# Two key groups in each attention step, two steps in one output bank, and expert weights stored with their biases

## The chip, the cores and the metric

The kernel runs on one core of a Trainium2 chip. A core has five engines that run side by side, each through its own list of instructions in order: TensorE (PE, with its weight loads, PEld), VectorE (DVE), ScalarE (ACT), GpSimd (POOL) and SyncE (SP, which issues most of the transfers). They meet at semaphores. The metric is device microseconds of one execution, median of three runs.

## The reference

Sixteen sequences of 512 tokens, 128 wide, go through a layer norm; attention and a mixture of experts work on the result side by side, and both are added to the input.

```python
xn = _layernorm(x, axis=-1)
# attention: 16 heads of width 8, 4 key/value groups
q = (x @ w_q).reshape(B, S, 16, 8); k = (x @ w_k).reshape(B, S, 4, 8); v = ...   # x here is xn
q, k = rope(rms_norm(q)), rope(rms_norm(k))
scores = tanh(einsum('bqhd,bkhd->bhqk', q, repeat(k, 4)) / sqrt(8) / 50) * 50
probs = softmax(where(causal, scores, -inf))
attn = einsum('bhqk,bkhd->bqhd', probs, repeat(v, 4)).reshape(B, S, 128) @ w_o
# experts: 8, each 128 -> 512 -> 128; every token takes its two best
top_v, top_i = top_k(xn @ Wr.T + br, 2); w = softmax(top_v)
o_e = relu(xn @ W1[e].T + b1[e]) @ W2[e].T + b2[e]
ffn = layer_norm(xn + sum_j w_j * o_{top_i[j]}) * gamma + beta
return x + attn + ffn
```

## The kernel before

**Attention.** A batch is one sequence. It is worked in four steps g = 0 to 3, one for each key group with its four heads; a step computes the scores of four heads (five score blocks of 1024 columns, `scores`, L668), ScalarE's tanh (L594) and exponential (L602, two a step), the causal mask on GpSimd (`mask`, L541), and one step later the product with V (`pv`, L683). Q and K are split into bf16 parts of which eight terms stand in 64 rows, so that two heads fill the 128 rows of an operand: even heads lie in rows 0 to 63, odd heads in rows 64 to 127. As both heads of such a pair use the same key group, each key group must be had in both halves; `k_rows` therefore keeps a fifth K row (group 0 again), and two transpose items of eight (`k_transpose`, L734) with a copy each (`take_k`, L1005) make a `kT` of four planes.

**The output of a step.** `v_aug` holds for each key group 32 columns: eight of V, a one that sums the probabilities, and zeros. `pv` writes for head h the partitions 32h to 32h + 31 of the bank `ps_y`. After each step `take_y` copies the bank to `y_raw` (L1021, VectorE); an item `y_transpose` (four transposes, L691) puts it into one of two banks `ps_misc`, and `normalise_y` divides by the sums (L1028, L1030) into `y_tok`. After four of them `y_tok` is transposed and multiplied with `w_out`.

**Experts.** Tokens are sorted by expert through indirect transfers: GpSimd scatters rows (`scatter`, L564) into a zeroed buffer `rows_in` in DRAM, in three parts of 4, 8 and 4 sequences; 149 tiles of 128 rows are worked as `slot` items; GpSimd scatters each result to `rows_out` (L572). For a tile SP issues five transfers (`load_rows` L438, `load_w1` L447 and L448, `load_w2` L453 and L455): the rows, W1, b1, W2, and b2 spread over all partitions. W1 is used by TensorE (L816), b1 by ScalarE's activation (L628), W2 by TensorE (L804), b2 by VectorE (L1138). Rings: four tiles of W1, W2 and b2, eight of b1, nine of rows. Before SP loads W1 again it waits until TensorE has made the hidden layer of four tiles ago (`hid_full`, L445).

**What sets the order.** `make_order` writes one list `ORDER` of items, and each engine runs through its own part of every item in that order. `attention_step(b, g)` gives the items of a step; the slots are spread over the steps 7 to 57, two to five a step, and routing items are put in at even places by the length of the step's list. All small TensorE outputs (`MISC`) share the two banks `ps_misc`: item n waits until VectorE, or ScalarE, has emptied item n - 2 (`fill`, `drain`). The steps g = 3 hold the K and Q transposes of the next batch, g = 0 its QKV products, g = 1 and 2 its norms and splits on VectorE. A step's number below is 4b + g.

**The start.** SP loads x and ten weight transfers; the first `qkv` waits for all ten. Then SP writes zeros to `rows_in` (18 transfers from a zeroed part of `probs`), which ScalarE waits for before it uses that part, in step 1.

## Time and profile before

| | us |
|---|---|
| median of 3 runs (lowest, highest) | 970.51 (968.54, 971.29) |
| the profiled execution | 966.75 |
| its span, first to last instruction | 965.0 |
| TensorE busy | 789.5 (82%) |
| VectorE busy | 741.5 (77%) |
| ScalarE busy | 759.0 (79%) |
| GpSimd busy | 474.8 (49%) |
| 16 transfer engines busy with SP's queue | 47.3% |

The shares are means over stretches with different limits: the start, up to about 45 us; the first scatters, up to 126 us; slots and attention side by side, up to 886 us, in which GpSimd has the second part's scatters from 200 to 345 us; and the end, in which the last outputs are finished. The granted clock of TensorE is given as a share: 1.00 is 2.4 GHz and 0.50 is 1.2 GHz, and a value between is the mean of a stretch that has both.

### The profile page before, as it was taken

Reading aid. Unit: us, or ns where it says so; the run is one execution under the profiler, and the core shown is the slowest. Engines: PE = TensorE matmul, PEld = TensorE weight load, DVE = VectorE, ACT = ScalarE, POOL = GpSimd, SP = SyncE. Lnnn points to the kernel's source line nnn. Section 1 sums busy time; section 2 is a strip of 40 time slices with the busy share of each in tenths; the row PEclk is TensorE's granted clock in tenths of the full one; section 3 lists DMA queues with packets and bytes.
Section 4 is the critical chain, followed back from the end, with each engine's and each line's share of the span. In section 5 each row is a group of like instructions: output and inputs, shape, how many; then the busy total and the mean of one; then the engine's idle time right before and its main releaser. Section 6 shows DMA issues by size and latency. Waiting matters only on the chain.

```text
span 965.0 us, 22282 instructions
## 1 busy us (share of the span) xinstructions
PE 789.5 (82%) x7280; PEld 548.7 (57%) x7280; DVE 741.5 (77%) x2195; ACT 759.0 (79%) x1068; POOL 474.8 (49%) x623
## 2 busy tenths in 40 slices
PE   3557599888889689988899899989999898885773
PEld 3414266665666566756576666667676675663221
DVE  6798878878487586866968688695858779779686
ACT  3279678779788598767989898799988888687890
POOL 1047834368888853433656576464543444334230
PEclk9668799999999799989999999999999999998875
DMA  7901144345666665444666757766566677660221
GB/s 208 406 28 37 35 126 115 108 129 140 172 159 157 152 177 159 137 137 118 168 194 193 199 146 196 184 169 181 164 177 202 192 208 216 184 176 9 66 66 44
DMA packets 146402, 145.55 MB, mean 151 GB/s; under 512 B 38176, under 2 KB 101408, under 8 KB 146288
## 3 DMA queue, kind: packets, MB, share of 16 engines
q1 hardware_dynamic: 137424, 125.90, 47.3%
q0 software_dynamic: 8864, 18.24, 5.3%
q8 instruction: 59, 0.97, 0.4%
q14 instruction: 55, 0.45, 0.2%
HBM read 110.95 MB, written 33.11 MB: 149 GB/s over the span
## 4 chain that ended last, share of the span: by engine, by line
PE 30%; DVE 29%; POOL 15%; ACT 10%; issue 8%; SPq 4%; DMA 3%; DVEq 0%
POOL rows_in L564 9%; PE ps_y L683 6%; PE ps_hid L816 6%; PE ps_misc L804 5%; ACT probs L594 4%; POOL probs L541 4%; ACT probs L602 3%; PE ps_score L668 3%; PE ps_misc L691 2%; POOL rows_out L572 2%; ACT hT L628 2%; PE ps_misc L743 2%; DVE xn_half L1191 2%; DVE xn_half L1186 2%; PE ps_misc L798 2%
## 5 line engine op out<-in xcount | busy, mean ns | idle before, releaser
L594 ACT ACTIVATE probs<-ps_score 128x1024 f32<-128x1024 f32 x320 | 325.4, 1055 | 61.9 <-PE ps_score L668 60.6
L541 POOL TENSOR_SCALAR_AFFINE_SELECT probs<-probs 128x512 f32<-128x512 f32 (+1 forms) x320 | 184.9, 602 | 274.6 <-ACT probs L602 274.2
L602 ACT ACTIVATE probs<-probs 128x2048 f32<-128x2048 f32 (+1 forms) x128 | 302.6, 2364 | 1.5
L628 ACT ACTIVATE hT<-ps_hid,b_t 128x128 f32<-128x128 f32 x596 | 173.3, 396 | 100.9 <-PE ps_hid L816 100.7
L572 POOL DMA_INDIRECT rows_out<-o_row,xs x149 | 151.9, 1020 | 146.9 <-DVE o_row L1142 118.1
L683 PE MATMUL ps_y<-probs,v_aug 128*32 128x512 f32 (+3 forms) x2048 | 181.1, 475 | 23.0 <-POOL probs L541 23.0
L816 PE MATMUL ps_hid<-xsT,w_t 128*128 128x128 f32 x1192 | 166.5, 285 | 9.9 <-DMA b_t<-in_b1t 4.6
L804 PE MATMUL ps_misc<-w_t,hT 128*128 128x128 f32 x1192 | 164.8, 284 | 2.2 <-DVE o_row L1138 2.2
L816 PEld LDWEIGHTS ps_hid<-xsT,w_t 128*128 128x128 f32 x1192 | 152.2, 200 | 13.6 <-DMA b_t<-in_b1t 7.7
L804 PEld LDWEIGHTS ps_misc<-w_t,hT 128*128 128x128 f32 x1192 | 157.2, 204 | 3.2 <-DVE o_row L1138 2.8
L668 PE MATMUL ps_score<-qT,kT 64*128 64x512 bf16 (+3 forms) x1024 | 118.0, 312 | 37.8 <-ACT probs L594 33.7
L564 POOL DMA_INDIRECT rows_in<-xn_half,slot_i x128 | 132.2, 1033 | 32.1 <-issue 30.4
L683 PEld LDWEIGHTS ps_y<-probs,v_aug 128*32 128x32 f32 x2048 | 55.8, 114 | 87.0 <-issue 42.8
L668 PEld LDWEIGHTS ps_score<-qT,kT 64*128 64x128 bf16 x1024 | 35.0, 95 | 118.9 <-ACT probs L594 59.3
L1134 DVE COPY xsT<-ps_misc 128x128 f32<-128x128 f32 x149 | 42.6, 286 | 71.2 <-PE ps_misc L804 69.7
L1021 DVE COPY y_raw<-ps_y 128x512 f32<-128x512 f32 x64 | 44.1, 689 | 39.6 <-PE ps_y L683 38.5
L798 PE MATMUL ps_misc<-ident,xs 128*128 128x128 f32 x149 | 49.7, 334 | 22.9 <-DVE o_row L1138 7.6
L1011 DVE COPY qT<-ps_misc 128x1024 bf16<-128x1024 bf16 x64 | 44.1, 689 | 30.8 <-PE ps_misc L743 30.1
L691 PE MATMUL ps_misc<-ident,y_raw 128*128 128x128 f32 x256 | 43.1, 295 | 18.6 <-DVE y_raw L1021 14.6
L798 PEld LDWEIGHTS ps_misc<-ident,xs 128*128 128x128 f32 x149 | 21.1, 142 | 62.2 <-issue 30.5
L1142 DVE TENSOR_TENSOR o_row<-o_row,xs 128x128 f32<-128x128 f32 x149 | 50.0, 335 | 5.2
L691 PEld LDWEIGHTS ps_misc<-ident,y_raw 128*128 128x128 f32 x256 | 30.5, 149 | 27.7 <-DVE y_raw L1021 17.4
(124 smaller groups left out, 932.3 us busy)
## 6 DMA issues: line engine op xcount, KB each, us to landing
w_t<-in_w1t SPq DMA_DIRECT2D x149, 256.0 KB
w_t<-in_w2t SPq DMA_DIRECT2D x149, 256.0 KB
rows_in<-probs SPq DMA_DIRECT2D x18, 580.5 KB, 8.4
xs<-rows_in SPq DMA_DIRECT2D x149, 64.5 KB, 3.0
b_t<-in_b SPq DMA_DIRECT2D x149, 64.0 KB
space<-rows_out SPq DMA_DIRECT2D x16, 512.0 KB, 5.1
x_res<-in_x SPq DMA_DIRECT2D x16, 256.0 KB, 3.7
out<-xn_half SPq DMA_DIRECT2D x16, 256.0 KB, 3.2
```

Of the source, the lines that this page charges most:

```text
L541: nc.gpsimd.affine_select(out=part, in_=part, compare_op=ALU.is_ge, fill=0.0, base=0, pattern=[[0, n] for n in part.shape[1:-1]] + [[1, P] ...
L564: pool.indirect_dma_start(rows_in[h], bass.IndirectOffsetOnAxis(ap=slot_i[:, j, t:t + 1], axis=0), xn_half[:, t % XT, :], None).then_inc(s ...
L572: pool.indirect_dma_start(rows_out[tile_part(m)], bass.IndirectOffsetOnAxis(ap=xs[m % X_RING][:, D:DW].bitcast(i32), axis=0), o_row[m % O_ ...
L594: nc.scalar.activation(probs[g % 2][:, k * SLOT:(k + 1) * SLOT], ps_score[(SLOTS * g + k) % 2][:, :], ACT.Tanh, scale=1.0 / (CAP * HD ** 0 ...
L602: nc.scalar.activation(v, v, ACT.Exp, scale=CAP).then_inc(exp_done, 1)
L628: last = nc.scalar.activation(hT[m % T_RING][:, c * P:(c + 1) * P], ps_hid[:, c * P:(c + 1) * P], ACT.Relu, bias=b1_t[m % B_RING][:, c:c + 1])
L668: last = nc.tensor.matmul(dst[:, at:at + cols], kT[par][rows, (g - head % 2) % KV, i * P:(i + 1) * P], qT[par][rows, head // 2, i * P:SEQ] ...
L683: last = nc.tensor.matmul(ps_y[32 * h:32 * h + 32, i * P:SEQ], v_aug[b % 2][:, i, g, :], probs[g % 2][:, at:at + SEQ - P * i], start=(i == ...
L691: last = nc.tensor.transpose(bank[:, t * P:(t + 1) * P], part(t), ident[:, :])
L798: last = nc.tensor.transpose(bank[:, 0:P], xs[s % X_RING][:, 0:D], ident[:, :])
L804: last = nc.tensor.matmul(bank[:, P:2 * P], hT[m % T_RING][:, c * P:(c + 1) * P], w2_t[m % W_RING][:, c * P:(c + 1) * P], start=(c == 0 an ...
L816: last = nc.tensor.matmul(ps_hid[:, c * P:(c + 1) * P], w1_t[m % W_RING][:, c * P:(c + 1) * P], xsT[m % T_RING][:, :], start=(c == 0), sto ...
```

## The change

**Heads.** A step no longer takes the four heads of one key group, but two heads each of two groups: steps 0 and 2 of a batch take groups 0 and 1, steps 1 and 3 take groups 2 and 3. Heads of even place then use the one group and heads of odd place the other, so that each half of the rows needs two groups only. `k_rows` loses its fifth row and its three copies a batch, one of two `k_transpose` items and one of two copies to `kT` go. The columns of `w_q` are put in the new order by four GpSimd copies at the start (from a staging place in `probs`), and the rows of `w_out` by eight transfers of 16 rows; the first `qkv` waits for the four copies, these for all 17 weight transfers.

**Order.** In the list of a step the second K item of g = 3 and the y items of g = 0 and g = 2 are gone; those of g = 1 and g = 3 stay in their places. Routing items shift by a place where a list became shorter: in step 27 `top` stood ahead of the y item and now stands behind it.

**Output bank.** In `v_aug` a group's nine columns stand in the first or the second half of the 32, by the step's parity, with zeros beside. Two steps add into the same bank; `take_y`, `y_transpose` and `normalise_y` run once for two steps, the last over twice as many columns. `take_qkv` writes `v_aug` in two copies.

**Weights.** At the start four transfers, DRAM to DRAM, write two tables: for each expert W1 with b1 (516 columns), and W2 with b2 spread over all rows (640 columns). A tile then needs one transfer for W1 and one for W2. As b1 now lies in the ring of W1, SP waits for ScalarE (`hid_free`) before it loads W1 again.

```diff
@@ attention_step @@
-             s(3), ("split", b + 1, 2), "slot", ("y_transpose", b, 0), ("pv", b, 1, 0), s(4), "slot", ("split", b + 1, 3),
+             s(3), ("split", b + 1, 2), "slot", ("pv", b, 1, 0), s(4), "slot", ("split", b + 1, 3),
@@ sync: start, tables, loads @@
-                    weights(((w_qkv[:, 0:HEADS * HD], w_q), (w_qkv[:, HEADS * HD:QK], w_k), (w_qkv[:, QK:QKV], w_v)))
+                    weights(((w_q_rows, w_q), (w_qkv[:, HEADS * HD:QK], w_k), (w_qkv[:, QK:QKV], w_v)))
...
+                    heads = w_o.rearrange("(p a s v d) c -> s v a p d c", p=2, a=2, s=2, v=2)
+                    weights([(w_out[2 * HD * n:2 * HD * (n + 1), :], heads[n // 4, n // 2 % 2, n % 2]) for n in range(HEADS // 2)])
...
+            def tables():
+                both = w1_b1.rearrange("p (e c) -> p e c", e=E)
+                sp.dma_start(both[:, :, 0:F], w1t.rearrange("p (e c) -> p e c", e=E)).then_inc(w1_b1_made, 16)
+                sp.dma_start(both[:, :, F:F + FC], b1t.rearrange("p (e c) -> p e c", e=E)).then_inc(w1_b1_made, 16)
+                both = w2_b2.rearrange("p (e c) -> p e c", e=E)
+                sp.dma_start(both[:, :, 0:F], w2t.rearrange("p (e c) d -> p e (c d)", e=E)).then_inc(w2_b2_made, 16)
+                sp.dma_start(both[:, :, F:F + D], b2.unsqueeze(0).broadcast_to([P, E, D])).then_inc(w2_b2_made, 16)
...
                 if n >= W_RING:
-                    sp.wait_ge(hid_full, n - W_RING + 1)
+                    sp.wait_ge(hid_free, n - W_RING + 1)
...
-                sp.dma_start(w1_t[n % W_RING][:, :], w1t[:, bass.ds(e * F, F)]).then_inc(w1_loaded[n % W_RING], 16)
-                sp.dma_start(b1_t[n % B_RING][:, :], b1t[:, bass.ds(e * FC, FC)]).then_inc(w1_loaded[n % W_RING], 16)
+                sp.dma_start(w1_t[n % W_RING][:, :], w1_b1[:, bass.ds(e * c, c)]).then_inc(w1_loaded[n % W_RING], 16)
...
-                sp.dma_start(w2_t[n % W_RING][:, :].rearrange("p (k d) -> p k d", d=D),
-                             w2t[:, bass.ds(e * FC, FC), :]).then_inc(w2_loaded[n % W_RING], 16)
-                sp.dma_start(b2_t[n % W_RING][:, :], b2[bass.ds(e, 1), :].broadcast_to([P, D])).then_inc(w2_loaded[n % W_RING], 16)
+                sp.dma_start(w2_t[n % W_RING][:, :], w2_b2[:, bass.ds(e * c, c)]).then_inc(w2_loaded[n % W_RING], 16)
@@ gpsimd: start @@
+            pool.wait_ge(w_loaded, 16 * W_LOADS)
+            for s in range(2):
+                for p in range(2):
+                    at = (2 * s + p) * REP * HD
+                    nc.gpsimd.tensor_copy(w_qkv[:, at:at + REP * HD].rearrange("k (v a d) -> k v a d", v=2, a=2),
+                                          w_q_rows.rearrange("k (p a s v d) -> k p s v a d", p=2, a=2, s=2, v=2)[:, p, s])\
+                        .then_inc(w_ordered, 1)
@@ tensor @@
-                    last = nc.tensor.matmul(dst[:, at:at + cols], kT[par][rows, (g - head % 2) % KV, i * P:(i + 1) * P],
+                    last = nc.tensor.matmul(dst[:, at:at + cols], kT[par][rows, g % 2, i * P:(i + 1) * P],
...
-                    if n >= 1:
-                        pe.wait_ge(y_free, n)
+                    if g % 2 == 0 and n >= 2:
+                        pe.wait_ge(y_free, n // 2)
...
-                        last = nc.tensor.matmul(ps_y[32 * h:32 * h + 32, i * P:SEQ], v_aug[b % 2][:, i, g, :],
-                                                probs[g % 2][:, at:at + SEQ - P * i], start=(i == 0), stop=(i == T - 1),
+                        last = nc.tensor.matmul(ps_y[32 * h:32 * h + 32, i * P:SEQ], v_aug[b % 2][:, i, g % 2, h % 2, :],
+                                                probs[g % 2][:, at:at + SEQ - P * i], start=(i == 0 and g % 2 == 0), stop=(i == T - 1 and g % 2 == 1),
@@ vector @@
-                    for g0, g1 in ((0, KV), (KV, KV + 1)):
-                        V.tensor_copy(k_rows[:, :, g0:g1, n:TERMS:3, :],
...
-                    if a[2] == 1:
+                    if a[2] == 1 and a[1] % 2 == 1:
                         take_y(a[0], a[1])
```

On TensorE, in step 31 (b = 7, g = 3), these rows stood between the step's first slot and its second; `k_rows` are the K transposes, `q_rows` those of Q, `xs` opens a slot:

```order
L734 MATMUL ps_misc1<-ident_b,k_rows 128x128 x8
L668 MATMUL ps_score1<-qT1,kT1 128x256 x4
L734 MATMUL ps_misc0<-ident_b,k_rows 128x128 x8
L743 MATMUL ps_misc1<-ident_b,q_rows 128x128 x8
L668 MATMUL ps_score0<-qT1,kT1 128x512 x2
L691 MATMUL ps_misc0<-ident,y_raw1 128x128 x4
L743 MATMUL ps_misc1<-ident_b,q_rows 128x128 x8
L798 MATMUL ps_misc0<-ident,xs3 128x128
```

and now these:

```order
L761 MATMUL ps_misc0<-ident_b,k_rows 128x128 x8
L695 MATMUL ps_score1<-qT1,kT1 128x256 x4
L770 MATMUL ps_misc1<-ident_b,q_rows 128x128 x8
L695 MATMUL ps_score0<-qT1,kT1 128x512 x2
L718 MATMUL ps_misc0<-ident,y_raw0 128x128 x4
L770 MATMUL ps_misc1<-ident_b,q_rows 128x128 x8
L825 MATMUL ps_misc0<-ident,xs3 128x128
```

One K item is gone; the y item keeps its place, and is that of the batch's first two steps.

On VectorE, the same step from its K copies to the copy of the output bank, before:

```order
L1005 COPY kT0<-ps_misc1 128x1024
L1005 COPY kT0<-ps_misc0 128x1024
L1011 COPY qT0<-ps_misc1 128x8x128
L1028 RECIPROCAL den1<-ps_misc0 128x16
L1030 TENSOR_TENSOR y_tok<-ps_misc0,den1 128x4x32
...
L1011 COPY qT0<-ps_misc1 128x8x128
L1021 COPY y_raw0<-ps_y 128x512
L914 TENSOR_SCALAR xn<-x_res,mv,rstd 128x128 x4
```

and now:

```order
L1033 COPY kT0<-ps_misc0 128x1024
L1039 COPY qT0<-ps_misc1 128x8x128
L1056 RECIPROCAL den0<-ps_misc0 128x32
L1059 TENSOR_TENSOR y_tok<-ps_misc0,den0 128x4x64
...
L1039 COPY qT0<-ps_misc1 128x8x128
L941 TENSOR_SCALAR xn<-x_res,mv,rstd 128x128 x4
```

One copy to `kT` and the copy of `ps_y` at the step's end are gone; the normalisation has twice the columns.

On SP, one tile in the slot stage, before (`TENSOR_LOAD` reads the tile's expert into a register, `ISA` works on registers; `w_b` are the two tables):

```order
L438 DMA xs<-rows_in 128x129
L446 TENSOR_LOAD tile_e
L446 ISA x2
L447 ISA
L447 DMA w_t<-in_w1t 128x512
L448 ISA
L448 DMA b_t<-in_b1t 128x4
L452 TENSOR_LOAD tile_e
L452 ISA x2
L453 ISA
L453 DMA w_t<-in_w2t 128x512
L455 ISA
```

and now:

```order
L451 DMA xs<-rows_in 128x129
L462 TENSOR_LOAD tile_e
L462 ISA x2
L464 ISA
L464 DMA w_t<-w_b 128x516
L468 TENSOR_LOAD tile_e
L468 ISA x2
L470 ISA
L470 DMA w_t<-w_b 128x640
```

Two transfers and what sets up their registers are gone (before, the transfer of b2, L455, follows the last row shown).

## Rows read from the trace of the kernel before

**Rows 1.** Busy time by stretch: start:end, length, each engine busy (count), granted clock, DMA share, GB/s
```profile
45.00:126.00 81.00, 51.83 (x441) 23.86 (x441) 69.98 (x225) 62.10 (x48) 52.24 (x66) 0.77 0.14 49
200.00:345.00 145.00, 121.36 (x1114) 86.13 (x1118) 100.10 (x283) 117.24 (x175) 116.82 (x142) 0.94 0.60 152
345.00:886.00 541.00, 484.76 (x4593) 353.04 (x4585) 416.56 (x1218) 461.66 (x711) 262.00 (x336) 0.97 0.61 171
```

**Rows 2.** Chain of waits from 200 to 345 us, shares of the stretch by line
```profile
by line: POOL rows_in L564 40.1%; POOL probs L541 16.9%; issue 16.0%; POOL rows_out L572 15.8%; DMA rows_in<-xn_half,slot_i 4.1%; DMA b_t<-in_b1t 1.7%; PE ps_hid L816 0.8%; ACT hT L628 0.8%; PE ps_y L683 0.7%; PE ps_misc L804 0.6%; PE ps_mi
```

**Rows 3.** Busy time, three attention steps one after the other, columns as in rows 1
```profile
511.00:524.60 13.60, 12.73 (x122) 9.59 (x121) 12.42 (x35) 13.20 (x24) 9.61 (x11) 1.00 0.74 225
524.60:535.90 11.30, 7.49 (x73) 4.82 (x76) 10.71 (x34) 11.22 (x16) 8.53 (x10) 1.00 0.70 183
535.90:554.20 18.30, 18.11 (x199) 13.92 (x192) 10.54 (x28) 13.55 (x24) 8.60 (x11) 1.00 0.73 205
```

**Rows 4.** Pieces of the chain: start, length (us), what; K transposes, copies to kT
```profile
126.80 0.55 PE ps_misc L734 x8
128.26 0.69 DVE kT L1005
...
361.13 0.57 PE ps_misc L734 x8
...
652.81 0.45 PE ps_misc L734 x8
...
830.57 0.59 DVE kT L1005
```

**Rows 5.** Pieces of the chain: y copies, reciprocals and one transpose of y
```profile
138.50 0.60 DVE y_raw L1021
...
154.74 0.18 DVE den L1028
...
554.86 0.45 PE ps_misc L691 x4
...
937.91 0.68 DVE y_raw L1021
...
943.86 0.18 DVE den L1028
```

**Rows 6.** Groups by line: engine, operation, tiles, shapes, count | busy us, mean ns | idle before
```profile
L1030 DVE TENSOR_TENSOR y_tok<-ps_misc,den 128x128 f32<-128x128 f32 x64 | 18.7, 292 | 2.2
L1112 DVE TENSOR_TENSOR space<-ps_misc,space 128x256 f32<-128x256 f32 (+1 forms) x3 | 1.5, 508 | 0.3 <-PE ps_misc L789 0.3
L931 DVE COPY v_aug<-ps_misc 128x64 f32<-128x64 f32 x32 | 6.9, 215 | 0.0
```

**Rows 7.** Timeline of TensorE at two long waits (idle time before it, and what ended it)
```profile
69.01 1.11 PE L691 MATMUL ps_misc<-ident,y_raw 128*128 128x128 f32 x4 [5.33 <-DVE y_raw L1021]
...
427.39 0.47 PE L798 MATMUL ps_misc<-ident,xs 128*128 128x128 f32 x1 [4.09 <-DVE y_tok L1030]
```

**Rows 8.** Busy time behind the second of these waits, columns as in rows 1
```profile
426.60:433.40 6.80, 6.01 (x29) 4.12 (x30) 2.08 (x8) 1.14 (x4) 0.98 (x1) 0.50 0.40 118
```

**Rows 9.** Timeline of SP's issues late in the span: start us, length us, what
```profile
719.00 0.43 SPq L438 DMA_DIRECT2D xs<-rows_in  x1
720.19 0.33 SPq L447 DMA_DIRECT2D w_t<-in_w1t  x1
720.70 0.33 SPq L448 DMA_DIRECT2D b_t<-in_b1t  x1
...
755.47 0.50 SPq L438 DMA_DIRECT2D xs<-rows_in  x1
```

**Rows 10.** Waits of SP: who for whom, us in total, times, longest us
```profile
SPq L446 <- PE ps_hid L816: 1.1, 5, 0.2
```

**Rows 11.** A piece of the chain at the start
```profile
7.43 5.30 DMA gb<-in_beta
```

**Rows 12.** Timeline of ScalarE behind the zeroing of the row buffers
```profile
51.76 1.94 ACT L594 ACTIVATE probs<-ps_score 128x1024 f32<-128x1024 f32 x2 [0.61 <-DMA rows_in<-probs]
```

More of the change, by code:

```diff
@@ L39 @@
 LEAD = X_RING // 2
-W_RING, B_RING = 4, 8
+W_RING = 4
 X_LOADS = 4
 PICK_RING = 3
-W_LOADS = 10
+W_LOADS = 17
+V_AT = 16
 MISC_RING = 2
@@ L71, in opening @@
             out += [("x_norm", k + 2)]
-    return out + [("k_transpose", 0, 0), ("k_transpose", 0, 1)] + [("q_transpose", 0, t) for t in range(T)]
+    return out + [("k_transpose", 0)] + [("q_transpose", 0, t) for t in range(T)]
 def router_extras():
@@ L218, in build_program @@
         u = xn_half[:, :, 0:D]
-        w1_t = [sb(f"w1_t{i}", [P, F]) for i in range(W_RING)]
-        w2_t = [sb(f"w2_t{i}", [P, F]) for i in range(W_RING)]
+        w1_t = [sb(f"w1_t{i}", [P, F + FC]) for i in range(W_RING)]
+        w2_t = [sb(f"w2_t{i}", [P, F + D]) for i in range(W_RING)]
         w_qkv = sb("w_qkv", [P, QKV])
@@ L224, in build_program @@
         br_sb = sb("br_sb", [P, E])
-        b1_t = [sb(f"b1_t{i}", [P, FC]) for i in range(B_RING)]
-        b2_t = [sb(f"b2_t{i}", [P, D]) for i in range(W_RING)]
         gb = sb("gb", [P, 2, D])
@@ L490, in finish @@
                              u[:, region(c):region(c) + T, :]).then_inc(out_stored[c % XB], 16)
+            tables()
             for part, *a in ORDER:
@@ L650, in _ @@
         def _(pe):
-            pe.wait_ge(consts_made, 12)
+            pe.wait_ge(consts_made, 14)
             def scores(b, g, k):
@@ L727, in k_transpose @@
             def k_transpose(item):
-                _, b, which = item
-                pe.wait_ge(rows_ready, b * 9 + 9)
+                b = item[1]
+                pe.wait_ge(rows_ready, b * 6 + 6)
                 bank = fill(pe, item)[:, :].bitcast(bf16)
@@ L930, in take_qkv @@
                               bank[:, :, 0:QK]).then_inc(qk_ready, 1)
-                V.tensor_copy(v_aug[b % 2][:, 2 * half:2 * half + 2, :, 0:HD],
-                              bank[:, :, QK:QKV].rearrange("p u (g d) -> p u g d", g=KV)).then_inc(free, 1)
+                for p in range(2):
+                    at, own = QK + 2 * HD * p, V_AT * p
+                    last = V.tensor_copy(v_aug[b % 2][:, 2 * half:2 * half + 2, p, :, own:own + HD],
+                                         bank[:, :, at:at + 2 * HD].rearrange("p u (a d) -> p u a d", a=2))
+                last.then_inc(free, 1)
             def qk_square(b):
@@ L1001, in take_k @@
             def take_k(item):
-                _, b, which = item
+                b = item[1]
                 bank, free = drain(dve, item)
-                V.tensor_copy(kT[b % 2][:, 2 * which:2 * which + 2, :],
+                V.tensor_copy(kT[b % 2][:, :, :],
                               bank[:, :].bitcast(bf16).rearrange("p (u c) -> p u c", u=2)).then_inc(free, 1)
@@ L1020, in take_y @@
                 dve.wait_ge(pv_done, b * 4 + (g + 1))
-                V.tensor_copy(y_raw[g % 2][:, :], ps_y[:, :]).then_inc(y_free, 1)
+                V.tensor_copy(y_raw[g // 2][:, :], ps_y[:, :]).then_inc(y_free, 1)
             def normalise_y(item):
-                _, b, g = item
+                _, b, s = item
                 bank, free = drain(dve, item)
-                bank = bank[:, :].rearrange("p (th c) -> p th c", c=32)
-                V.reciprocal(den[g % 2][:, :], bank[:, :, HD]).then_inc(den_ready, 1)
-                dve.wait_ge(den_ready, b * 4 + (g + 1))
-                V.tensor_tensor(
-                    y_tok[:, :, g * REP * HD:(g + 1) * REP * HD].rearrange("p t (h d) -> p t h d", d=HD),
-                    bank[:, :, 0:HD].rearrange("p (t h) d -> p t h d", t=T),
-                    den[g % 2][:, :].rearrange("p (t h) -> p t h", t=T).unsqueeze(3).broadcast_to([P, T, REP, HD]),
-                    ALU.mult).then_inc(free, 1)
+                bank = bank[:, :].rearrange("p (n c) -> p n c", c=V_AT)
+                V.reciprocal(den[s][:, :], bank[:, :, HD]).then_inc(den_ready, 1)
+                dve.wait_ge(den_ready, b * 2 + (s + 1))
+                half = slice(s * HEADS * HD // 2, (s + 1) * HEADS * HD // 2)
+                V.tensor_tensor(y_tok[:, :, half].rearrange("p t (n d) -> p t n d", d=HD),
+                                bank[:, :, 0:HD].rearrange("p (t n) d -> p t n d", t=T),
+                                den[s][:, :].rearrange("p (t n) -> p t n", t=T).unsqueeze(3).broadcast_to([P, T, 2 * REP, HD]),
+                                ALU.mult).then_inc(free, 1)
             def add_out(item):
@@ L1137, in slot @@
                         dve.wait_ge(o_stored[m % O_RING], 16 * (m // O_RING))
-                    last = V.tensor_tensor(o_row[m % O_RING][:, :], bank[:, P:2 * P], b2_t[m % W_RING][:, :], ALU.add)
+                    last = V.tensor_tensor(o_row[m % O_RING][:, :], bank[:, P:2 * P], w2_t[m % W_RING][:, F:F + D], ALU.add)
                 last.then_inc(free, 1)
```

62 lines of the change are left out of this document (36 added, 26 removed).

## The prediction

> **What bounds the kernel now.** I read first the busy time of the engines by stretches of the span [rows 1], then the chain of waits by line in the stretch where GpSimd is nearly always busy [rows 2], then single attention steps [rows 3], and last the pieces of the chain that the change removes [rows 4, 5]. No engine bounds the whole; the stretches have different limits, and only some of them are touched.
>
> From 200 to 345 us GpSimd works 116.82 of 145.00 us, and the chain there is its scatters, masks and row stores, 40.1 + 16.9 + 15.8% with 16.0% of issue between them [rows 1, 2]. The change takes nothing from GpSimd after the start. TensorE and VectorE can get faster there and the time stays: I count nothing for these 145 us.
>
> From 345 to 886 us ScalarE works 461.66 of 541.00 us, TensorE 484.76, VectorE 416.56 [rows 1]. Here a light step and a heavy one take turns. The light step at 524.60 takes 11.30 us with ScalarE busy for 11.22; TensorE has 7.49 us of work in it. Such a step cannot become shorter by anything in this change. The heavy step at 535.90, in which the transposes of K and Q for the next batch stand (g = 3), takes 18.30 us with TensorE busy 18.11 and ScalarE 13.55 [rows 3]. So work that goes out of the steps with g = 3 and g = 1 is time, up to the distance to ScalarE (4.7 us here), and work that goes out of the light ones is mostly not. The three changed things must therefore be sorted by the step in which they stood.
>
> **K transposes.** One item of eight transposes and one copy to kT go out of each batch, both in the step with g = 3. On the chain both items of a batch follow each other in six batches, the first at 126.80, the last at 652.81; between the two stands a score block that remains, so what goes is the second item alone, 0.57 us at 361.13, 0.45 to 0.57 in all [rows 4]: 6 x 0.5 = 3.0. Eight copies to kT of about 0.6 are on the chain from 128.26 to 830.57; one of a batch's two goes, so 4 x 0.6 = 2.4 [rows 4]. Together **-5.4**. What is late next is the first Q transpose, which follows at once in the order. At 535.90 ScalarE still has 4.7 us of slack, so I count this in full.
>
> **Copies of the output bank.** A copy of ps_y is now made after the steps g = 1 and g = 3 of the keys alone. The copy of pv(b, 0) stood in the step g = 1 and that of pv(b, 2) in g = 3; both go, and the two that stay stand in the light steps. On the chain eight copies of the kind that goes are to be found, from 138.50 to 937.91, 0.60 to 0.69 each [rows 5]: 8 x 0.65 = **-5.2**. The matmul that follows an even step no longer waits for such a copy, but that wait is not on the chain anyway.
>
> **Transposes and normalisation of y.** Two of four items of a batch go, those in g = 0 and g = 2, the light steps. Of 23 normalisations on the chain, from 154.74 to 943.86, five are of that kind; I place each by its step. They carry 5 x 0.5 (0.18 for the reciprocal as the chain has it, 0.29 for the multiply), and two of them a transpose item of 0.45 more, as at 554.86: 3.4 us [rows 5, 6]. The other 18 stay and become longer: the multiply works on 256 columns, not 128, and the nearest row for 256 columns out of PSUM is 508 ns against 292 [rows 6]. That is at least nothing and at most a doubling (+0.5 with the reciprocal); I take +0.22, the row of the right size, and 18 x 0.22 = 4.0. Sum **+0.6**: this part of the edit, which looks like the largest, gives nothing, because it stood in the cover of ScalarE.
>
> **Small copies on VectorE.** Three copies of the fifth K row go per batch, and each of two v_aug copies (215 ns, [rows 6]) becomes two of half the size, +0 to +0.22 each. All are of a few dozen columns; I set the three that go against the two that come. **0**, with +-1.
>
> **A new place.** In one batch the y item stood behind the routing step `top`, and TensorE waited 4.09 us for the bank that this item held; it then worked at a granted clock of 0.50 for 6.8 us [rows 7, 8]. In the new order the item stands ahead of `top`. The next Q transpose waits for `top` instead, but a slot and a pv block can go ahead of it. Between 0 and -4.1; I take **-2**.
>
> **SP's queue and the tables.** A tile costs SP five transfers now, three afterwards. Ten tiles from 719.00 to 755.47 take 36.47 us, 4.05 a tile, with SP issuing nearly without a pause; an issue costs 0.51 from start to start (720.19 to 720.70) [rows 9]. Two fewer are 1.02 a tile, 10 us for these ten if SP alone held them. But they lie in the stretch in which ScalarE fills the light steps, and I can see room only in the heavy ones: **-2**, with 0 and -10 as ends. The load of W1 now waits until ScalarE has read its biases, not until TensorE has read the weights. Behind that wait stand W2 of the tile and the next rows. SP's whole wait there is 1.1 us now [rows 10]; the load is used three tiles later, so a few tenths are covered.
> The Trainium skill, "DMA: Bandwidth & Descriptors", section "Issuing engines are not separate DMA queues", holds that the time to initiate a DMA is usually small beside the DMA itself; by it the issue saving would be 0 and the gain 2 us smaller. The ten tiles above disagree in that SP has hardly a pause there, and agree in that no engine is seen to be idle for it for long.
>
> **The opening.** The first qkv is released by the last weight transfer, issued at 7.43 and landed 5.30 later [rows 11]. Seven more issues at 0.5 us each put the last of them near 11. It carries 16 rows, not 128, so it may land sooner after its issue: between +0 and +3.7 for qkv. Four GpSimd copies of 32 columns stand before it; their nearest row is VectorE's copy of 64 (0.22, [rows 6]), so 0.9, with 0 and 1.8 as ends. That is +0 to +5.5 at the start; I take +3. Against it stand one K item and three small copies less before the first scores, about -1. The zeroing goes out of the same queue and is late by the seven issues too, 3.7 us; ScalarE waits for it at 51.76 [rows 12], so by then it is some 3.5 us behind whatever the opening does. Then TensorE's wait of 5.33 us for y_raw at 69.01, in the first step with g = 2, is gone with its item [rows 7]. GpSimd, which bounds what follows, starts its masks on what ScalarE delivers behind this. Together **0**, with -4 to +4. The tables' 4.7 MB run behind the zeros, while the DMA share from 45 to 126 us is 0.14 [rows 1]: hidden.
>
> **Sum**: -5.4 - 5.2 + 0.6 + 0 - 2 - 2 + 0 = -14.0. The profiled execution took 966.75 us (span 965.0) and would take 952.8; it lies 3.8 below the median of the runs, 970.51, and I predict for the median 970.5 - 14 = **956.5 us**. With the ends of the unknown terms (the opening 4 either way, the new place 2, y 3, the small copies 1, which will not all fall on one side) this case reaches from 950 to 964.
>
> **The rivals.**
> *SP was the bound late.* From 719 to 755 us SP issues without a pause [rows 9]. If these ten tiles lose 1.02 us each in full, the time is 956.5 - 8 = 948, and with the opening's good end 944. For it: nothing else in the trace keeps so steady a period there. Against: the light steps are full on ScalarE.
> *Nothing is gained.* The heavy steps shrink, but TensorE and VectorE lie so close in them that the other one takes over, the remaining y items become twice as long, and the opening costs 4: -5.4 x 1/3 - 5.2 x 1/3 + 3 + 4 = +3.5 with no help from SP and the new place, and -0.5 if the opening costs nothing: 970 to 974. For it: in the step at 511 us or so both are near 12.5 of 13.6 [rows 3]; against: in the one at 535.90 VectorE works 10.54 of 18.30, so TensorE's gain is free there.
> *The clock falls more often: slower.* After the wait of 4.09 us TensorE ran at 0.50 of its clock, 1.2 instead of 2.4 GHz, for 6.8 us; where TensorE bounds, such a stretch costs half its length, 3.4 us [rows 8]. The light steps lose a y item of some 0.5 us out of TensorE's 7.49 [rows 3]. If that lets the clock fall ahead of the step g = 3, once in each of the nine batches between 345 and 886 us, it costs 9 x 3.4 = 31 and the time is 956.5 + 31 = 987; from five falls on the gain is gone. Against: the step at 524.60 has TensorE busy for only two thirds, and it and the heavy one behind it keep 1.00 [rows 3].
> The Trainium skill, "TensorE: Matmul & The Clock Gate", section "HAM oscillation — how this bites in real kernels", tells of kernels that lose the clock at every gap between bursts of matmuls. The trace agrees for waits of about 4 us, not for the light steps as they are.
>
> **How the numbers follow.** Forecast 0.57; SP 0.16; nothing gained 0.18; clock 0.09. A measurement of this kernel tells about 0.3%, 2.9 us, from no change. The first two are faster: 0.73. Of the third nearly all is within 0.3%: 0.17. The fourth, and a rest of the third, is slower: 0.10. The range must leave out no more than 0.2: it goes from 943, the good end of the SP case, to 972, the middle of the third; above lie the clock and half of the third, 0.18.
>
> **What would show it.** Right: the steps with g = 3 shorter by 1 us or more with TensorE still full, light steps at 11.2 as before, 200 to 345 us as long as before, the first qkv 2 to 4 us later, SP idle between tiles from 700 us on. Wrong: heavy steps unchanged with VectorE in TensorE's place (nothing gained); heavy steps that begin at a clock of 0.5 where they had 1.0 (clock); SP waiting long for ScalarE's hidden layer, or a first slot later than now by over 4 us.

## The result, and the profile after

| | before | after |
|---|---|---|
| median of four runs each, us | 970.34 | **943.06** (940.56 to 945.75) |
| ratio, with its 95% interval | | 0.9733 [0.9702, 0.9763] |
| profiled execution, us | 966.75 (span 965.0) | 945.75 (span 944.0) |
| TensorE, VectorE, ScalarE, GpSimd busy, us | 789.5, 741.5, 759.0, 474.8 | 767.2, 707.9, 758.0, 470.8 |

The change gives 27 us, where 14 were forecast; the time lies on the lower edge of the range (943), inside it by less than the measurement can tell. The direction was right, the size half of what came. The two profiled executions differ by 21.0 us only: that of before (966.75) lies below its timed runs (968.54 and more), that of after is the slowest of its four.

**Where it went, by stretches.** Busy time of the kernel after in the stretches that answer to [rows 1], columns as there. The two ends at 349 and 867 us stand at the same place of the program as 345 and 886 before.

```profile
45.00:126.00 81.00, 50.06 (x403) 21.67 (x405) 65.85 (x213) 62.91 (x48) 51.66 (x66) 0.71 0.40 123
200.00:349.00 149.00, 119.95 (x1070) 84.96 (x1074) 95.02 (x268) 116.36 (x172) 118.72 (x145) 0.91 0.52 148
349.00:867.00 518.00, 469.71 (x4445) 341.90 (x4435) 398.96 (x1138) 461.33 (x711) 258.68 (x336) 0.97 0.61 179
```

The stretch that GpSimd fills did not get shorter; in this execution it is 4 us longer. Nearly all of the gain lies in the third stretch, 541 to 518 us; 15 of these 23 us lie in its nine steps g = 3 (23 to 55). ScalarE's work there is the same (461.66 and 461.33). TensorE's and VectorE's fell by 15 and 18 us, and ScalarE now works 89% of the time instead of 85.

**Single steps.** The same three steps as in [rows 3], in the kernel after:

```profile
507.20:520.90 13.70, 12.34 (x116) 9.00 (x115) 12.65 (x34) 13.30 (x24) 10.02 (x11) 1.00 0.61 164
520.90:532.10 11.20, 10.28 (x102) 7.25 (x101) 10.40 (x30) 11.17 (x16) 8.47 (x10) 1.00 0.79 240
532.10:547.50 15.40, 14.98 (x163) 11.36 (x159) 9.25 (x26) 13.49 (x24) 8.43 (x11) 1.00 0.80 235
```

The heavy step (g = 3) shrank from 18.3 to 15.4 us, by 3 us, and not by the 0.57 us of a K item and the 0.65 of a copy [rows 4, 5]. TensorE is still full in it. The light step in front of it (g = 2) is as long as before, since ScalarE fills it, but TensorE does 10.28 us of work in it where it did 7.49. Work has moved from the heavy step into the light one. What let it move stands in TensorE's timeline. First the kernel before, from 529 us, still inside its light step (start, length, what, and in brackets the idle time before it and who ended it):

```profile
529.31 1.06 PE L683 MATMUL ps_y<-probs,v_aug 128*32 128x512 f32 x8
530.31 0.39 PE L668 MATMUL ps_score<-qT,kT 64*128 64x128 bf16 x4
533.65 1.13 PE L707 MATMUL ps_misc<-w_out,yT 128*128 128x128 f32 x8 [2.95 <-DVE o_row L1138]
534.71 1.40 PE L683 MATMUL ps_y<-probs,v_aug 128*32 128x384 f32 x20
```

The output projection (L707) waits 2.95 us for a bank, which VectorE's instruction L1138 gives back. VectorE in the same stretch of the kernel before:

```profile
530.62 1.29 DVE L991 COPY k_rows<-part 128x384 bf16<-128x384 bf16 x2
531.83 0.55 DVE L996 COPY q_rows<-part 128x1536 bf16<-128x1536 bf16 x1
532.30 0.34 DVE L991 COPY k_rows<-part 128x384 bf16<-128x384 bf16 x2
532.56 0.55 DVE L996 COPY q_rows<-part 128x1536 bf16<-128x1536 bf16 x1
533.03 0.28 DVE L1134 COPY xsT<-ps_misc 128x128 f32<-128x128 f32 x1
533.23 0.28 DVE L1138 TENSOR_TENSOR o_row<-ps_misc,b_t 128x128 f32<-128x128 f32 x1
```

VectorE runs through the split pieces for the next batch and only then empties the slot's bank (L1134, L1138). There are two `ps_misc` banks, taken in turn. In the order slot, y item, output projection, the third takes the bank of the first. The kernel after, in the same place:

```profile
526.10 0.39 PE L695 MATMUL ps_score<-qT,kT 64*128 64x128 bf16 x4
526.42 1.16 PE L734 MATMUL ps_misc<-w_out,yT 128*128 128x128 f32 x8
527.51 1.50 PE L710 MATMUL ps_y<-probs,v_aug 128*32 128x384 f32 x24
529.75 0.33 PE L825 MATMUL ps_misc<-ident,xs 128*128 128x128 f32 x1 [0.74 <-DVE o_row L1166]
```

Without the y item the projection takes the bank of the `y_tok` item, which is long free. It and the output block go ahead at once, the wait is 0.74 us (of the slot behind them), and the step's last slot still fits into the light step.

Before, a wait of nearly 3 us ahead of the projection stands in two of the nine light steps g = 2 from step 22 to 54, in 30 and 34. Over all nine TensorE waits 10.4 us for VectorE before the change and 3.6 us after it.

**The other rows.** The wait of [rows 7] at the routing work is gone, the bank comes after 0.42 us; a later Q transpose waits 2.03 instead (TensorE, kernel after):

```profile
426.69 0.33 PE L825 MATMUL ps_misc<-ident,xs 128*128 128x128 f32 x1 [0.42 <-DVE y_tok L1059]
...
431.84 0.62 PE L770 MATMUL ps_misc<-ident_b,q_rows 128*128 128x128 bf16 x8 [2.03 <-DVE qT L1039]
```

That step (27; steps are counted through all batches, four to a batch, and reckoned from the end of one step's second exponential to that of the next) took 23.0 us and takes 19.1. The first qkv, whose last weight landed at 12.73 before [rows 11], starts at 15.02, held by GpSimd's reordering of the weights:

```profile
15.02 1.97 PE L750 MATMUL ps_misc<-w_qkv,xnT 128*128 128x192 f32 x5 [3.30 <-POOL w_qkv L551]
```

The groups that answer to [rows 6]: the multiply of y on 256 columns takes 424 ns against 292, the copies of V 179 against 215.

```profile
L1059 DVE TENSOR_TENSOR y_tok<-ps_misc,den 128x256 f32<-128x256 f32 x32 | 13.6, 424 | 1.1
L960 DVE COPY v_aug<-ps_misc 128x32 f32<-128x32 f32 x64 | 8.9, 179 | 0.0
```

SP's waits after the change (who for whom, us in total, times, longest). It now idles 231.2 us for the next rows, where before (L438 there) it did so for 104.0:

```profile
SPq L451 <- DMA rows_out<-o_row,xs: 231.2, 89, 14.0
SPq L462 <- ACT hT L655: 9.6, 8, 4.9
```

### The profile page after: what moved, and what is told of

Same layout as the page of the kernel before. It is cut to its first block, busy times and chain, and to the rows that moved or that the text cites. A ratio compares the mean times of both kernels' runs of the same rounds, so it can differ in the third digit from the quotient of the medians.

```text
span 944.0 us, 20686 instructions
## 1 busy us (share of the span) xinstructions
PE 767.2 (81%) x7024; PEld 531.7 (56%) x7024; DVE 707.9 (75%) x2067; ACT 758.0 (80%) x1068; POOL 470.8 (50%) x629
## 4 chain that ended last, share of the span: by engine, by line
PE 30%; DVE 19%; POOL 17%; ACT 15%; issue 10%; DMA 6%; SPq 4%; DVEq 0%; ACTq 0%; POOLq 0%
POOL rows_in L591 10%; PE ps_hid L843 7%; ACT probs L621 6%; PE ps_misc L831 6%; PE ps_y L710 5%; ACT probs L629 5%; POOL probs L568 4%; ACT hT L655 4%; PE ps_score L695 3%; POOL rows_out L599 3%; SPq L430 2%; PE ps_misc L718 2%; PE ps_misc L770 2%; PE ps_misc L825 2%; DMA rows_in<-xn_half,slot_i 2%
## 5 line engine op out<-in xcount | busy, mean ns | idle before, releaser
L568 POOL TENSOR_SCALAR_AFFINE_SELECT probs<-probs 128x512 f32<-128x512 f32 (+1 forms) x320 | 181.7, 593 | 255.2 <-ACT probs L629 254.6
L655 ACT ACTIVATE hT<-ps_hid,w_t 128x128 f32<-128x128 f32 x596 | 174.4, 402 | 81.0 <-PE ps_hid L843 80.4
L831 PEld LDWEIGHTS ps_misc<-w_t,hT 128*128 128x128 f32 x1192 | 159.3, 206 | 3.6 <-DVE o_row L1166 3.1
L843 PEld LDWEIGHTS ps_hid<-xsT,w_t 128*128 128x128 f32 x1192 | 153.5, 201 | 13.5 <-issue 8.8
L825 PE MATMUL ps_misc<-ident,xs 128*128 128x128 f32 x149 | 49.9, 335 | 17.8 <-DVE o_row L1166 5.2
L1170 DVE TENSOR_TENSOR o_row<-o_row,xs 128x128 f32<-128x128 f32 x149 | 55.8, 375 | 5.1
L770 PE MATMUL ps_misc<-ident_b,q_rows 128*128 128x128 bf16 x512 | 41.8, 229 | 8.2 <-DVE qT L1039 6.0
L770 PEld LDWEIGHTS ps_misc<-ident_b,q_rows 128*128 128x128 bf16 x512 | 32.5, 103 | 26.8 <-issue 10.9
L1049 DVE COPY y_raw<-ps_y 128x512 f32<-128x512 f32 x32 | 22.0, 687 | 28.7 <-PE ps_y L710 28.4
```

What stands on the lines that cost most here:

```text
L568: nc.gpsimd.affine_select(out=part, in_=part, compare_op=ALU.is_ge, fill=0.0, base=0, pattern=[[0, n] for n in part.shape[1:-1]] + [[1, P] ...
L655: last = nc.scalar.activation(hT[m % T_RING][:, c * P:(c + 1) * P], ps_hid[:, c * P:(c + 1) * P], ACT.Relu, bias=w1_t[m % W_RING][:, F + c ...
L770: last = nc.tensor.transpose(bank[:, j * P:(j + 1) * P], q_rows[:, t, 2 * j:2 * j + 2, :, :].rearrange("p h r d -> p (h r d)"), ident_b[:, :])
L825: last = nc.tensor.transpose(bank[:, 0:P], xs[s % X_RING][:, 0:D], ident[:, :])
L831: last = nc.tensor.matmul(bank[:, P:2 * P], hT[m % T_RING][:, c * P:(c + 1) * P], w2_t[m % W_RING][:, c * P:(c + 1) * P], start=(c == 0 an ...
L843: last = nc.tensor.matmul(ps_hid[:, c * P:(c + 1) * P], w1_t[m % W_RING][:, c * P:(c + 1) * P], xsT[m % T_RING][:, :], start=(c == 0), sto ...
```

## The experiments

All ratios are to the kernel before, timed on the same chip; each has an interval of about +-0.003, or 3 us, and a difference of two of them about +-4 us. Runs of one kernel spread over some 8 to 12 us (940.5 to 948.3 in the first experiment), so single executions are compared by their steps and not by their length.

### The attention alone, and the tables alone

The changed attention with the four transfers a tile of the kernel before; in `load_w1`, and likewise for W2 and b2:

```
-  sp.dma_start(w1_t[n % W_RING][:, :], w1_b1[:, bass.ds(e * c, c)]).then_inc(w1_loaded[n % W_RING], 16)
+  sp.dma_start(w1_t[n % W_RING][:, :], w1t[:, bass.ds(e * F, F)]).then_inc(w1_loaded[n % W_RING], 16)
+  sp.dma_start(b1_t[n % B_RING][:, :], b1t[:, bass.ds(e * FC, FC)]).then_inc(w1_loaded[n % W_RING], 16)
...
-  tables()
```

> The changed attention (one K item a batch, output bank copied every second step, half the y items) with the weight transfers of the kernel before: W1, b1, W2 and b2 apart, no tables. The whole change gave 970.3 - 943.1 = 27 us. Theory 'attention': the surplus over the forecast comes from the steps g = 2, where in the kernel before TensorE waited 2.9 us for a bank behind the y item (479 and 534 us) and did the last slot one step later; then nearly all is here: 944 to 950 us. Rival 'SP was the bound late': the two transfers a tile gave 10 to 13 us, and without them the time is 953 to 957 us, with the ten tiles after 700 us again about 4 us apart.

Measured: 944.81 us, 0.9747 [0.9718, 0.9776].

The kernel before with the same edit the other way round, its attention untouched:

> The kernel before with the tables alone: W1 with b1 and W2 with b2 in DRAM, two weight transfers a tile, attention as before. Theory 'attention': SP is relieved but had time, 964 to 968 us (2 to 6 us of 970). Rival 'SP was the bound late': 957 to 960 us, and the gain lies after 700 us.

Measured: 971.66 us, 1.0011 [0.9983, 1.004].

The attention gives everything, the tables nothing that can be measured. Without the tables SP still issues one tile in about 4 us, as in [rows 9] (ten tiles from 717.71 to 758.07 us), and the time is that of the whole change. In the kernel with the tables alone step 49 (at 731 us before) fell from 17.20 to 15.20 us; but others grew, step 37 from 14.54 to 16.69. In that kernel TensorE still waits for the bank in the light steps, and now and then for W1; the load that it waits for in step 37 stood in SP's queue behind one of rows, which had waited 5.0 us for its buffer:

```profile
536.48 1.83 PE L720 MATMUL ps_misc<-w_out,yT 128*128 128x128 f32 x7 [2.92 <-DVE o_row L1151]
...
580.45 1.86 PE L829 MATMUL ps_hid<-xsT,w_t 128*128 128x128 f32 x7 [2.00 <-DMA w_t<-w_b]
```

In the other one, with b1 loaded apart, TensorE waits 8.8 us in all for b1, the longest 2.7, and it is as fast as the whole change, within the interval. That those waits stood where TensorE had time is likely, but not shown.

```profile
PE ps_hid L830 <- DMA b_t<-in_b1t: 8.8, 10, 2.7
```

### Each part of the attention put back

Three kernels, each the changed one with one kind of work restored into spare tiles.

First the second K item, in the step g = 3 (eight transposes, and a copy into `k_spare`):

```
-  (s(0), s(1), "slot", ("k_transpose", b + 1), s(2), "slot", ("exp", b, 3, 0),
+  (s(0), s(1), "slot", ("k_transpose", b + 1), s(2), ("k_again", b + 1), "slot", ("exp", b, 3, 0),
```

> The changed kernel with a second K item in each batch, as in the kernel before: eight transposes and a copy, into a spare tile, behind the first item and a score block. It prices the term 'K transposes' alone. As forecast: 5.4 us more, 948 to 949 us, and the steps g = 3 (15.32 us) 0.6 us longer. If the term was too small and the item costs more on VectorE's side too: 950 to 953 us. If it is hidden: 943 us.

Measured: 955.54 us, 0.9848 [0.9815, 0.988]: 11.2 us more than the change. By its trace the nine steps g = 3 from step 23 to 55 are 10.1 us longer together: step 27 by 3.3, the others by 0.5 to 1.6. The execution profiled is the fastest of six (947.95 us) and as a whole only 2.2 us longer than that of the change; its steps 12 to 21 are 5.5 us shorter. In step 27 the additional item moved the routing work, which `make_order` puts in the middle of the step's list, ahead of the y item, and the wait of [rows 7] is back:

```profile
424.72 0.48 PE L826 MATMUL ps_misc<-ident,xs 128*128 128x128 f32 x1 [4.33 <-DVE y_tok L1061]
```

So this kernel undoes two terms of the sum, the K transposes and the new place, and its time holds both.

Next the copy of the output bank after every step, with TensorE's wait for it:

```
-  if a[2] == 1 and a[1] % 2 == 1:
+  if a[2] == 1:
       take_y(a[0], a[1])
...
-  V.tensor_copy(y_raw[g // 2][:, :], ps_y[:, :]).then_inc(y_free, 1)
+  V.tensor_copy(y_raw[g // 2][:, :] if g % 2 else y_spare[:, :], ps_y[:, :]).then_inc(y_free, 1)
...
-  if g % 2 == 0 and n >= 2:
-      pe.wait_ge(y_free, n // 2)
+  if n >= 1:
+      pe.wait_ge(y_free, n)
```

> The changed kernel with the copy of the output bank made after every step again, in the even steps into a spare tile, and TensorE waiting for it before the next block as in the kernel before. It prices the term 'copies of the output bank' alone. As forecast: 5.2 us more, 948 us. If the copies were in the cover of TensorE or ScalarE: 943 to 945 us. If the wait of TensorE for the copy counts too: 950 us or more.

Measured: 947.09 us, 0.9755 [0.9725, 0.9785]: 2.1 us more, not to be told from nothing. The 32 copies are there (686 ns each), and the heavy step is as long as without them, 15.40 us, with VectorE busy for 9.68 instead of 9.25 (a group by line, and the busy time of that step):

```profile
L1050 DVE COPY y_spare<-ps_y 128x512 f32<-128x512 f32 x32 | 21.9, 686 | 10.1 <-PE ps_y L711 9.7 <-DVE qT L1040 0.3
...
525.60:541.00 15.40, 14.99 (x162) 11.36 (x159) 9.68 (x27) 13.43 (x24) 8.41 (x11) 1.00 0.75 217
```

Last the two y items, in the steps g = 0 and g = 2:

```
-  ((("normalise_x", b + 1), s(0), s(1), "slot", s(2), "slot", ("exp", b, 0, 0),
+  ((("normalise_x", b + 1), s(0), s(1), "slot", ("y_again", b - 1, 1), s(2), "slot", ("exp", b, 0, 0),
...
-  s(3), ("split", b + 1, 2), "slot", ("pv", b, 1, 0), s(4), "slot", ("split", b + 1, 3),
+  s(3), ("split", b + 1, 2), "slot", ("y_again", b, 0), ("pv", b, 1, 0), s(4), "slot", ("split", b + 1, 3),
```

> The changed kernel with the two y items that went out of each batch put back in their places (steps g = 0 and g = 2), as transposes and a normalisation of 128 columns into spare tiles; the items of 256 columns stay. As forecast, where these items stood in ScalarE's cover: 0 to 3.4 us more, 943 to 946 us. If the surplus lies here, TensorE waits ahead of the output projection again (2.9 us behind VectorE's split pieces), the steps g = 3 at 481 and 532 us go from 15.3 to about 18 us, and the whole is 8 to 14 us more, 951 to 957 us.

Measured: 956.89 us, 0.9871 [0.984, 0.9903]: 13.4 us more. TensorE's wait ahead of the output projection is back, in the same two steps:

```profile
477.70 1.13 PE L740 MATMUL ps_misc<-w_out,yT 128*128 128x128 f32 x8 [2.39 <-DVE o_row L1185]
...
531.56 1.83 PE L740 MATMUL ps_misc<-w_out,yT 128*128 128x128 f32 x7 [2.69 <-DVE o_row L1185]
```

and in the nine light steps g = 2 TensorE waits 13.5 us for VectorE, where it was 3.6 after the change. The long heavy step is back too (busy time of the light step at 522.8 and the heavy one behind it):

```profile
522.80:534.00 11.20, 7.64 (x57) 5.17 (x59) 10.02 (x31) 11.17 (x16) 8.36 (x10) 0.89 0.67 194
534.00:553.40 19.40, 18.98 (x204) 14.11 (x197) 10.74 (x28) 13.67 (x25) 8.83 (x11) 0.98 0.65 190
```

The three prices are 11.2 + 2.1 + 13.4 = 26.7 us, as much as the change gave: each was put back alone and they add up, to within the intervals, which are some 8 us for this comparison.

### The place of the y item at the routing work

```
+  if n == 27:
+      k = step.index(("top", 2))
+      step[k - 1:k + 1] = [step[k], step[k - 1]]
```

> The changed kernel with one item exchanged in one step (27): the y item stands behind the routing work again, as in the kernel before. It prices the term 'a new place' alone. TensorE should wait some 4 us there for the bank again and the step go from 19.1 to 22 or 23 us: 3 to 4 us more, 946 to 947 us. If the time of that step is lost to something else, 943 us and a step of 19 us.

Measured: 947.51 us, 0.9769 [0.9739, 0.9799]: 3.5 us more, which the times alone do not tell from nothing. TensorE waits as before, though in this execution the step itself is only 1.8 us longer than after the change (20.85):

```profile
426.95 0.48 PE L829 MATMUL ps_misc<-ident,xs 128*128 128x128 f32 x1 [4.51 <-DVE y_tok L1063]
```

### The y item of the kernel before, moved within its light step

If the wait for the bank in the light steps costs time in the heavy steps behind, moving the y item out of its way should give part of the gain with no work removed. First behind the output projection:

```
-  s(3), ("split", b + 1, 2), "slot", ("y_transpose", b, 0), ("pv", b, 1, 0), s(4), "slot", ("split", b + 1, 3),
-  ("exp", b, 2, 1), ("out_proj", b - 1), ("pv", b, 1, 1), "slot"),
+  s(3), ("split", b + 1, 2), "slot", ("pv", b, 1, 0), s(4), "slot", ("split", b + 1, 3),
+  ("exp", b, 2, 1), ("out_proj", b - 1), ("y_transpose", b, 0), ("pv", b, 1, 1), "slot"),
```

> The kernel before with one item moved in the steps g = 2: the y item of the same batch stands behind the output projection instead of ahead of the pv block; all work is still there. Theory 'attention': TensorE's waits of 2.88 and 2.95 us ahead of the output projection go, the steps g = 3 at 481.5 and 535.9 (18.3 us) lose up to 3 us each, in all 3 to 8 us: 962 to 967 us. Rival: the y item's place is of no matter since ScalarE fills these steps, 969 to 972 us; or the wait moves to the y item itself and stays as long.

Measured: 972.5 us, 1.0012 [0.999, 1.0033]. The last alternative: the wait moved to the y item itself, which now takes the slot's bank, and the output block stands behind it. The heavy steps 31 and 35 took 17.8 and 19.4 us, against 18.3 and 18.4 before. In its profiled execution this kernel was also 6.8 us behind by the end of step 22, as the next one was.

```profile
539.54 1.09 PE L691 MATMUL ps_misc<-ident,y_raw 128*128 128x128 f32 x4 [2.30 <-DVE o_row L1138]
```

Then to the end of the step, behind the output block and the last slot:

```
+  ("exp", b, 2, 1), ("out_proj", b - 1), ("pv", b, 1, 1), "slot", ("y_transpose", b, 0)),
```

> The kernel before with the y item of the step g = 2 at that step's end, behind the second pv block and the slots: neither it nor the output projection stands then where TensorE has nothing else to do while VectorE works off the split pieces. If the surplus comes from TensorE's idle time in these steps, the waits of 2.9 us go, the steps g = 3 at 481.5 and 535.9 us lose up to 3 us each and the whole takes 962 to 967 us. If it is of no matter, 969 to 972 us, as with the item between the output projection and the pv block, where the wait was still 2.22 us.

Measured: 970.78 us, 1.0011 [0.9988, 1.0034]: nothing gained as a whole, although the steps did what was expected. The light step holds 9.65 us of TensorE's work, and the heavy one takes 16.4 us instead of 18.3:

```profile
529.40:540.70 11.30, 9.65 (x95) 6.79 (x93) 10.74 (x33) 11.27 (x17) 8.69 (x10) 1.00 0.76 205
540.70:557.10 16.40, 16.11 (x173) 12.00 (x172) 10.39 (x30) 13.59 (x24) 8.44 (x11) 1.00 0.75 215
```

But at the end of step 22 the kernel was 6.5 us behind the kernel before, most of it lost in the steps 7 and 11 (3.8 and 2.3 us). In step 11 the bank that the item takes is emptied only behind VectorE's routing work, which runs until 183.9 us:

```profile
184.64 1.09 PE L691 MATMUL ps_misc<-ident,y_raw 128*128 128x128 f32 x4 [3.35 <-DVE x_res L1040]
```

So the same move from batch 7 on alone:

```
+  if g == 2 and b >= 7:
+      step.remove(("y_transpose", b, 0))
+      step.append(("y_transpose", b, 0))
```

> The kernel before with the y item of the steps g = 2 at their end, from batch 7 on (step 30) alone; up to there everything is as before. With the item at the end in all batches the steps at 31 and 35 lost 2 us each, but the run had lost 6.5 us by 366 us, most of it in the steps 7 and 11, and the time was that of before. If that is why nothing was left, this kernel keeps the gain of 4 to 5 us: 965 to 967 us. If the gain is given back later in any case, 969 to 972 us.

Measured: 964.31 us, 0.9939 [0.9911, 0.9967]. Five us are gained by the place of one item in nine light steps; in its trace the heavy steps 31 and 35 are 2.0 us shorter each than before. So the early loss, and not a later one, had eaten the gain.

### A version that goes further

The remaining y item of the heavy step moved into the next light one:

```
-  ((("normalise_x", b + 1), s(0), s(1), "slot", s(2), "slot", ("exp", b, 0, 0),
+  ((("normalise_x", b + 1), s(0), s(1), "slot", ("y_transpose", b - 1, 0), s(2), "slot", ("exp", b, 0, 0),
...
-  ("q_transpose", b + 1, 0), s(3), ("y_transpose", b, 0), ("q_transpose", b + 1, 1), "slot", ("pv", b, 2, 0),
+  ("q_transpose", b + 1, 0), s(3), ("q_transpose", b + 1, 1), "slot", ("pv", b, 2, 0),
```

> The changed kernel with one item moved: the y item of a batch's first two key groups goes from the step g = 3 into the step g = 0 of the next batch, which ScalarE fills. If TensorE alone sets the steps g = 3 (15.3 us with 14.4 to 15.0 of work), each loses its 0.5 us, 9 of them 4 to 5 us: 938 to 940 us. If the item in the light step stops TensorE as the item in g = 2 did in the kernel before, nothing is gained or some us are lost: 943 to 950 us.

Measured: **936.95 us**, 0.9662 [0.9625, 0.9698], 3.4% below the kernel before and the fastest of the study. The heavy step takes 14.3 us, all of it TensorE's work:

```profile
523.60:537.90 14.30, 14.30 (x155) 10.99 (x153) 8.03 (x24) 13.28 (x24) 8.43 (x11) 1.00 0.64 191
```

The same without the tables:

> The attention of the changed kernel with the y item in the next light step, and the weight transfers of the kernel before (four a tile, no tables). With the tables the ratio was 0.9662. If the tables bring nothing also where TensorE is relieved further, the ratio is 0.963 to 0.969 (934 to 940 us). If SP comes to bound once the steps g = 3 are shorter, 0.972 or more (944 us).

Measured: 937.67 us, 0.9675 [0.9641, 0.9708]. The tables bring nothing here either.

The same with the tables and `W_RING = 5`:

> The kernel with the y item in the next light step (936.95 us, ratio 0.9662), and five buffers for the weight tiles instead of four. With tables the load of W1 waits until ScalarE has read its biases; TensorE's waits for W1 of 1.76 and 1.69 us at 347 and 569 us in the changed kernel may come from it. If so, they go and the ratio is 0.960 to 0.964 (931 to 935 us). If they come from the DMA queue and not from the ring, the ratio stays at 0.964 to 0.969.

Measured: 940.79 us, 0.9684 [0.9652, 0.9715]. TensorE waits 1.3 us in all for the weights, and without the fifth buffer it was 1.5: the 3.9 us of the changed kernel had mostly gone with the other order, and the ring is not what they came from in a way that costs time. SP's wait for ScalarE fell from 9.1 to 5.8 us, to no effect.

## Why the prediction was right in direction and half in size

**Transposes and normalisation of y: the step that failed.** The prediction put the items that go at 3.4 us, those that stay at +4.0, and said of the whole that it "gives nothing, because it stood in the cover of ScalarE". Measured, the items that go are worth 13.4. It had read the light step in [rows 3] rightly as one that ScalarE fills, and from TensorE's 7.49 us of work in 11.30 it concluded that TensorE had time there. Of these 3.8 us of idle time 2.95 was the wait for the bank, and the heavy step behind it is TensorE's. What TensorE does not get done in the light step it does in the heavy one, nearly one for one: with the y item at the end of the step it did 2.16 us more in the light step and 2.00 less in the heavy one. So most of the price of a y item is not its own 0.5 us but the waits that its bank makes, 10 us more in the nine light steps with the items back; these waits were in the trace of before, and no term of the sum had them. The y item at the end of the step, from batch 7 on, shows the price of its place without any work removed: 5 us. What the items in g = 0 and in g = 2 cost apart was not measured. The multiply that grew was over-priced: 424 - 292 = 0.13 us each, not 0.22.

**K transposes and new place.** Forecast 5.4 + 2 = 7.4, measured 11.2 +-4, of which the place alone is 3.5 +-4 (within its 0 to 4.1, near the good end). The first was counted by its visits on the chain of waits, six items and four copies. In the trace with the item put back all nine steps g = 3 from 23 to 55 are longer, so the chain, which is one path through the trace, seems to have counted too few; by the times the difference is not clear.

**Copies of the output bank.** Forecast 5.2, measured 2.1 +-4. They are on the chain eight times, but VectorE has 6 us to spare in a heavy step. Why they are on the chain and yet cost little stays open. That this term and the one before come out right together (13.3 for 12.6) is luck as far as the medians go: one is too low, the other too high. The small copies, put at 0, had no run of their own.

**SP's queue and the tables.** Forecast 2, measured 1.4 +-4 one way and -1.1 +-2.8 the other. The Trainium skill, "DMA: Bandwidth & Descriptors", section "Issuing engines are not separate DMA queues", holds that the time to initiate a transfer is usually small beside the transfer, and by it the term would have been 0. These two runs agree with it better than with the reading of [rows 9]. SP's wait for ScalarE before W1, taken as "a few tenths", is 9.6 us in all and 4.9 at most after the change; where a fifth buffer took 3.3 us off such waits, nothing was gained.

**Opening, and the stretch of GpSimd.** Forecast 0. The first qkv came about 2 us later, as said, and at the end of step 6 the two kernels stand at 126.3 and 126.0 us. In the stretch of GpSimd the forecast was no change. The steps 12 to 21 took 147.4 us before and 152.2 after, and 150.6 to 151.8 in the other kernels with one K item and unmoved y items, so 3 to 5 us were lost there, half of it in step 12 (15.4 to 17.9). The shorter list of step 11 had moved a routing item there too, which the prediction did not count: `rank` now stands behind a slot and directly ahead of the last Q transpose. VectorE's 5 us of routing work therefore start when TensorE has done that slot, the last copy of Q comes behind them, and TensorE waits 4.1 us for it ahead of its scores, where it was 2.9. The kernel with the second K item put back has the old order in step 11 and the old wait (first the kernel after, then that one; DVEq is VectorE's queue), and its steps 12 to 21 take 146.7 us:

```profile
202.73 1.04 PE L695 MATMUL ps_score<-qT,kT 64*128 64x512 bf16 x6 [4.12 <-DVEq L1044]
...
199.61 0.61 PE L696 MATMUL ps_score<-qT,kT 64*128 64x512 bf16 x6 [2.89 <-DVEq L1046]
```

What the other half of the loss comes from stays open.

**The rivals.** SP as the late bound came closest by its number (944 to 948) and is wrong by its mechanism: SP relieved alone gives nothing. That the time still lies in the range is luck: the low end of the range was that rival's. Nothing gained is out. That the clock falls more often is out for the change: of its nine light steps g = 2 from 22 on one has a granted clock below 1.00 (0.86 in step 22), as before the change (0.86 in step 38). With the y items back the granted clock was 0.89 in the step at 522.8 us, and the heavy step behind it took 19.4 us; one batch earlier, with a wait of 2.39 us and no fall, it took 17.4.

Of the signs named ahead, light steps at 11.2, qkv 2 us later, and SP idle between tiles came. Steps g = 3 shorter by over 1 us came in four of nine (27 to 39); the other five lost 0.3 to 0.9. The stretch of GpSimd was not as long as before. None of them could tell 14 us from 27. The sign that would have, TensorE's work in the light step, was not among them.

## What to carry to other kernels

Idle time of an engine in a step that another engine fills is free only if the next step is not this engine's: read two steps together, and look up what each long idle time waits for. In a ring of two banks every item waits for the one two places ahead of it to be emptied, behind all that the emptying engine has in its queue; an item there is priced by whom it makes wait, not by its own length. And price a bundle by putting its parts back one at a time: here three prices added up to the whole, within the intervals.

## What the runs showed that was not expected

- Moving work without shortening it gave 5 us (one y item within nine light steps) and 7 us (the last y item into the light step g = 0, by the ratios), against 27 us for all that the change removes.
- TensorE's clock did not follow the length of the wait before it. After 2.95 us in the light step of the kernel before it stayed at 1.00 [rows 3]; after 2.69 us in the same step, with the y items put back, it was 0.89 in the mean. The traces do not show what decides, and executions of one kernel differ by it (a mean granted clock of 0.908 to 0.924 in the four runs after the change).
- The 4.7 MB of tables raised the share of the DMA engines from 45 to 126 us from 0.14 to 0.40, and the end of that stretch did not move.
